# The variance of a layer norm: 256-column products and a transposition, or the squares as stationary operand and one moving column

## The chip, the cores and the metric

The kernel runs on one core of one Trainium2 chip. The metric is device time in microseconds, from the start to the end of one execution. A core has TensorE (products, "PE" in the profile, its weight loads "PEld"), VectorE ("DVE"), ScalarE ("ACT"), GpSimd ("POOL") and SyncE ("SP", which only issues transfers here).

## The reference, cut to what matters

A language-model tower over 8 sequences of 256 tokens with 256 channels: token embedding, a global causal attention, and then six layers of a local attention and a gated feed-forward network. The feed-forward network starts with a layer norm, and so does what follows the global attention.

```python
def _layernorm(x, axis=-1, eps=1e-05):
    m = jnp.mean(x, axis=axis, keepdims=True)
    v = jnp.var(x, axis=axis, keepdims=True)
    return (x - m) / jnp.sqrt(v + eps)
...
def ffn_layer(x, g, bln, W1, b1, W2, b2):
    mu = x.mean(-1, keepdims=True)
    var = ((x - mu) ** 2).mean(-1, keepdims=True)
    xn = (x - mu) / jnp.sqrt(var + 1e-05) * g + bln
    hg = xn @ W1 + b1
    a, gate = jnp.split(hg, 2, -1)
    return a * jax.nn.gelu(gate, approximate=False) @ W2 + b2
for i in range(DEPTH):
    x = attn_layer(shift_tokens(x), Wqkv[i], q_scale[i], k_scale[i], Wo[i]) + x
    x = ffn_layer(shift_tokens(x), ln_g[i], ln_b[i], W1[i], b1[i], W2[i], b2[i]) + x
```

## The kernel before

All sequences stay in on-chip memory with the channels on the partitions: two halves of 128 channels (KD = 2) by 256 tokens, which are two tiles of 128 tokens (TT = 2). The program is written engine by engine; each engine runs its own list of instructions in order and waits on semaphores. The loop runs over "bodies". A body `b` holds up to four pieces of work of different sequences: the projections of sequence s (`b.q`, twelve chunks, `project`), the attention of sequence s-1 (`b.a`), the layer norm and the first half of the feed-forward network of sequence s-2 (`b.f`), and the second half of that of sequence s-3 (`b.d`, `down`). A stage has eight sequences; there are one global stage and six layers, 56 bodies with a layer norm in all, and a short tail in which the pieces run out one after the other. `global_step` and `local_step` give the order in each engine, written by hand. Products that must be precise but fast split their operands into a rounded part and a rest (lines 478 to 480, 593 to 596, 645 to 647); the layer norm's own products are plain f32.

The layer norm of one body, in order of its dependences:

- TensorE, `ln_mean` (line 606): products of `onesN` (all entries 1/256) as stationary operand with the 256 tokens of each half as moving operand. The mean of each token stands in every partition of `O[:, 0:SEQ]`.
- VectorE, `centre` (line 1306): `xf` = x - mean. ScalarE, `squares` (line 963): `sqF` = `xf` squared, 128x512.
- TensorE, `ln_var` (line 613): the same sum over `sqF` into `O[:, SEQ:2*SEQ]`.
- VectorE, `variance` (line 1311): adds 1e-5 over all 128x256 into `var`, which is the first half of `sqF`.
- TensorE, `ln_turn` (line 620): two transpositions of `var`, so that the tokens stand on the partitions.
- VectorE, `root` (line 1168, the line of the helper `copy`): copies one column of each tile to `rt`, 128x2.
- GpSimd, `root` (line 1587): `ry` = `rt` to the power -1/2, 128x2.
- TensorE, `ln_spread` (line 627): two transpositions of `ry`, spread over 128 columns, back to `O[:, SEQ:2*SEQ]`.
- VectorE, `normalise` (line 1321): `xf` times that.

In a layer's body TensorE runs project 0, `ln_var`, project 1, `ln_turn`, project 2, the transpositions of the probabilities (`turn_ps`, line 550), `ln_spread`. In a global body it runs `ln_var`, the scores (lines 533 and 525), `ln_turn`, `turn_ps`, project 3, `ln_spread`. On VectorE the add stands behind the scaling of the probabilities (`scale_p`, line 1266) and ahead of `rotate(b, 0)`; the copy stands behind that rotation in a layer's body and behind the second one in a global body. The semaphore `v_ln` counts VectorE's four steps of a layer norm (`N_LN`), `pe_ln` TensorE's four.

Of the kernel before, what the change touches and what calls it, by code (L numbers as in the profile page):

```python
# [30 lines left out]
P = 128  # L31
KD = DIM // P
# [19 lines left out]

N_NEWTON = 11
N_LN = 4

Stage = namedtuple("Stage", "kind seq layer")

# [47 lines left out]
def tower_kernel(nc, ids, emb_w, emb_u, wq, wk, wv, bqkv, wo, bo, l_wqkv, l_qk_scale, l_wo, l_par,  # L106
# [7 lines left out]
    with ctx:  # L114
# [71 lines left out]

        xf = sb("xf", [P, KD, SEQ])
        sqF = sb("sqF", [P, KD, SEQ])
        var = sqF[:, 0, :]

        ry = sb("ry", [P, TT])
        rt = sb("rt", [P, TT])
# [258 lines left out]
        def _(pe):  # L451
# [157 lines left out]
            def ln_var(b):  # L609

                pe.wait_ge(a_sq, b.n_ln + 1)
                for k in range(KD):
                    last = mm(O[:, SEQ:2 * SEQ], onesN[:, :], sqF[:, k, :], start=(k == 0), stop=(k == KD - 1))
                last.then_inc(pe_ln, 1)

            def ln_turn(b):

                pe.wait_ge(v_ln, N_LN * b.n_ln + 2)
                for t in range(TT):
                    last = nc.tensor.transpose(O[:, t * P:(t + 1) * P], var[:, t * P:(t + 1) * P], idf[:, :])  # L620
                last.then_inc(pe_ln, 1)

            def ln_spread(b):
# [50 lines left out]
            def global_step(b):  # L674

                turn_qk(b, 0)
                project(b, 0)
                scores(b, 0)
                turn_qk(b, 1)
                if b.f:  # L680
                    ln_mean(b)
                project(b, 1)
                project(b, 2)
                if b.f:
                    ln_var(b)
                scores(b, 1)
                if b.f:
                    ln_turn(b)
                turn_ps(b, 0)
                project(b, 3)  # L690
                if b.f:
                    ln_spread(b)
                turn_qk(b, 2)
                project(b, 4)
                values(b, 0)
                scores(b, 2)
                turn_ps(b, 1)
                project(b, 5)
                values(b, 1)
                turn_qk(b, 3)  # L700
                project(b, 6)
                scores(b, 3)
                turn_ps(b, 2)
                project(b, 7)
                values(b, 2)
                project(b, 8)
                out_project(b, (0, 1, 2, 3))
                project(b, 9)
                turn_ps(b, 3)
                out_project(b, (4, 5))  # L710
                values(b, 3)
                project(b, 10)
                project(b, 11)
                out_project(b, (6, 7))

            def local_step(b):

                ffn = b.f is not None and b.f.kind == "L"
                if b.a:
                    turn_qk(b, 0)  # L720
                if b.d:
                    down(b, 0)
                if b.a:
                    scores(b, 0)
                    turn_qk(b, 1)
                if b.f:
                    ln_mean(b)
                if b.d:
                    down(b, 1)
                if b.q:  # L730
                    project(b, 0)
                if b.f:
                    ln_var(b)
                if b.q:
                    project(b, 1)
                if b.f:
                    ln_turn(b)
                if b.q:
                    project(b, 2)
                if b.a:  # L740
                    turn_ps(b, 0)
                if b.f:
                    ln_spread(b)
                if b.a:
                    scores(b, 1)
                if b.q:
                    project(b, 3)
                if b.a:
                    values(b, 0)
                if b.q:  # L750
                    project(b, 4)
                if b.a:
                    turn_qk(b, 2)
                if ffn:
                    up(b, 0)
                    up(b, 1)
                    up(b, 2)
                if b.a:
                    turn_ps(b, 1)
                    scores(b, 2)  # L760
                if b.q:
                    project(b, 5)
                if b.a:
                    values(b, 1)
                if ffn:
                    up(b, 3)
                if b.a:
                    turn_qk(b, 3)
                if b.q:
                    project(b, 6)  # L770
                if ffn:
                    up(b, 4)
                if b.q:
                    project(b, 7)
                if b.a:
                    turn_ps(b, 2)
                    scores(b, 3)
                    values(b, 2)
                if ffn:
                    up(b, 5)  # L780
                if b.q:
                    project(b, 8)
                    project(b, 9)
                if b.a:
                    out_project(b, (0, 1, 2, 3))
                    turn_ps(b, 3)
                    out_project(b, (4, 5))
                    values(b, 3)
                if b.q:
                    project(b, 10)  # L790
                    project(b, 11)
                if b.a:
                    out_project(b, (6, 7))
# [45 lines left out]
        def _(act):  # L839
# [119 lines left out]

            def squares(b):  # L960
                act.wait_ge(v_ln, N_LN * b.n_ln + 1)
                act.wait_ge(pe_ln, 4 * b.n_ln)
                f(sqF[:, :, :], xf[:, :, :], ACT.Square).then_inc(a_sq, 1)

            def gelus(b, slot):
# [174 lines left out]
        def _(dve):  # L1140
# [159 lines left out]

            def centre(b):
                n = b.n_ln
                dve.wait_ge(pe_ln, 4 * n + 1)
                dve.wait_ge(a_sq, n)
                for k in range(KD):
                    last = v.tensor_tensor(xf[:, k, None, :], residual(b.f, k), O[:, None, 0:SEQ], ALU.subtract)
                last.then_inc(v_ln, 1)

            def variance(b):
                dve.wait_ge(pe_ln, 4 * b.n_ln + 2)  # L1310
                v.tensor_scalar(var[:, :], O[:, SEQ:2 * SEQ], 1e-5, None, ALU.add).then_inc(v_ln, 1)

            def root(b):

                dve.wait_ge(pe_ln, 4 * b.n_ln + 3)
                copy(rt[:, :], O[:, 0:SEQ:P]).then_inc(v_ln, 1)

            def normalise(b):
                n = b.n_ln
                dve.wait_ge(pe_ln, 4 * n + 4)  # L1320
                v.tensor_tensor(xf[:, :, :], xf[:, :, :], O[:, None, SEQ:2 * SEQ].to_broadcast((P, KD, SEQ)),
                                ALU.mult).then_inc(v_ln, 1)
                dve.wait_ge(v_ln, N_LN * (n + 1))
                if b.f.kind == "G":
                    copy(xT[:, :, ds(b.f.seq, 1), 1:SEQ + 1], xf[:, :, None, :]).then_inc(v_xn, 1)
# [72 lines left out]
            def global_step(b):  # L1398

                take_rest(b)  # L1400
                add_global(b)
                evac_k(b, 0)
                maxima(b, 0)
                if b.f:
                    centre(b)
                evac_q(b, 1)
                evac_k(b, 1)
                if b.q.kind == "L":
                    layer_tables(b)
                rotate(b, 0)  # L1410
                scale_p(b, 0)
                if b.f:
                    variance(b)
                rotate(b, 1)
                if b.f:
                    root(b)
                maxima(b, 1)
                if b.f:
                    normalise(b)
                evac_q(b, 2)  # L1420
                evac_k(b, 2)
                rotate(b, 2)
                scale_p(b, 1)
                evac_o(b, 0)
                rotate(b, 3)
                norms(b, 0)
                maxima(b, 2)
                evac_q(b, 3)
                evac_k(b, 3)
                scale_p(b, 2)  # L1430
                evac_o(b, 1)
                rotate(b, 4)
                maxima(b, 3)
                rotate(b, 5)
                scale_p(b, 3)
                evac_o(b, 2)
                rotate(b, 6)
                rotate(b, 7)
                norms(b, 1)
                evac_o(b, 3)  # L1440

            def local_step(b):
# [22 lines left out]
                    layer_tables(b)  # L1465
                if b.q:
                    rotate(b, 0)
                if b.f:
                    root(b)
                if b.q:  # L1470
                    rotate(b, 1)
                if b.f:
# [109 lines left out]
        def _(pool):  # L1582
            p = nc.gpsimd

            def root(b):
                pool.wait_ge(v_ln, N_LN * b.n_ln + 3)
                p.tensor_tensor(ry[:, :], rt[:, :], minus_half[:, 0:1].to_broadcast((P, TT)), ALU.pow).then_inc(g_root, 1)  # L1587

            def chunk(slot):
# [150 lines left out]
```

## Time and profile before

| what | value |
|---|---|
| median of 3 runs | 3364.34 us (3364.24 to 3364.39) |
| the profiled execution | 3368.2 us |
| its span, first to last instruction | 3366.4 us |
| TensorE, products busy | 3179.6 us, 94% |
| TensorE, weight loads busy | 2753.8 us, 82% |
| VectorE busy | 2749.1 us, 82% |
| ScalarE busy | 2306.5 us, 69% |
| GpSimd busy | 1823.5 us, 54% |
| mean granted clock of TensorE | 0.992 |

Times in the profile are microseconds from the span's first instruction unless they are marked ns. A record of TensorE begins when its operand starts to stream and ends when the last result has left the array, so that records overlap; the weight load of a product is a record of its own on "PEld". The profile stems from one execution, and the times shown ahead of it from others.

### The profile page before, as it was taken

The numbers are of one execution on the slowest core, as the hardware profiler recorded it, in microseconds if no ns is written. First come the engines' busy times: TensorE is split into PE (matmuls) and PEld (weight loads), VectorE is DVE, ScalarE is ACT, GpSimd is POOL, SyncE is SP. The second block draws the span as 40 slices with busy tenths as digits, with TensorE's granted clock in tenths as the row PEclk, the third lists the DMA queues.
The fourth block names the chain that finished last, engine by engine and source line by source line (L and its number), as shares of the span: only waits on it lengthen the run. The fifth ranks groups of instructions, "written<-read, shape, count | busy, mean of one in ns | idle before, by whom it ended". The sixth has DMA issues, their size and how long they took to land.

```text
span 3366.4 us, 86707 instructions
## 1 busy us (share of the span) xinstructions
PE 3179.6 (94%) x28608; PEld 2753.8 (82%) x28608; DVE 2749.1 (82%) x8032; ACT 2306.5 (69%) x6773; POOL 1823.5 (54%) x1101
## 2 busy tenths in 40 slices
PE   3899998899999999999999999999999999999997
PEld 2777777788888888888888888888888888888886
DVE  6787878888888888888888888888888888888874
ACT  2566667767677767677676767676776768676763
POOL 5311124755567565666555675656665556755550
PEclk9999999999999999999999999999999999999998
DMA  4000011000010000100000110001000001100001
GB/s 116 4 5 6 4 35 48 1 1 0 7 37 31 10 0 0 43 14 27 1 0 13 31 33 8 0 0 43 14 27 1 0 7 37 35 6 0 0 0 51
DMA packets 45098, 58.79 MB, mean 17 GB/s; under 512 B 15632, under 2 KB 32012, under 8 KB 44696
## 3 DMA queue, kind: packets, MB, share of 16 engines
q1 hardware_dynamic: 43288, 51.11, 4.9%
q0 software_dynamic: 1536, 4.20, 0.5%
q8 instruction: 151, 2.47, 0.3%
q14 instruction: 123, 1.01, 0.1%
HBM read 51.10 MB, written 4.19 MB: 16 GB/s over the span
## 4 chain that ended last, share of the span: by engine, by line
PE 61%; DVE 16%; ACT 11%; issue 10%; ACTq 0%; DMA 0%; DVEq 0%; POOL 0%; POOLq 0%; SPq 0%
PE A L657 7%; PE A L478 7%; PE A L480 6%; PE A L479 6%; PE T L498 4%; PE O L570 3%; PE S L525 3%; PE T L550 3%; DVE t L1288 3%; ACT Pr L927 3%; PE S L593 3%; PE S L595 3%; PE S L596 3%; DVE Pr L1266 2%; DVE qr L1284 2%
## 5 line engine op out<-in xcount | busy, mean ns | idle before, releaser
L1595 POOL TENSOR_TENSOR qr<-qr,t 128x512 f32<-128x512 f32 x448 | 604.0, 1349 | 960.5 <-DVE t L1288 960.5
L927 ACT ACTIVATE Pr<-Pr,nm 128x128 f32<-128x128 f32 x1536 | 594.5, 388 | 253.1 <-DVE nm L1227 252.6
L478 PE MATMUL A<-Wh,xsh 128*128 128x512 f32 x1344 | 581.0, 432 | 11.0 <-DVE xT L1388 9.9
L479 PE MATMUL A<-Wl,xsh 128*128 128x512 f32 x1344 | 534.7, 398 | 0.0
L480 PE MATMUL A<-Wh,xsl 128*128 128x512 f32 x1344 | 534.4, 398 | 0.0
L1604 POOL TENSOR_TENSOR rn<-ssq,minus_half 128x32 f32<-128x32 f32 x96 | 520.7, 5424 | 0.0
L1616 POOL TENSOR_TENSOR qr<-qr,rn 128x512 f32<-128x512 f32 x384 | 446.5, 1192 | 7.5
L1266 DVE TENSOR_TENSOR Pr<-Pr,rr 128x512 f32<-128x512 f32 x448 | 434.8, 1010 | 7.7
L1227 DVE CUSTOM_DVE_ANT_0 Pr<-S,mk 128x128 f32<-128x128 f32 x1792 | 402.3, 283 | 22.2 <-issue 21.9
L1288 DVE TENSOR_TENSOR t<-raw,tab 128x512 f32<-128x512 f32 x448 | 404.8, 903 | 0.0
L1284 DVE TENSOR_TENSOR qr<-raw,tab 128x512 f32<-128x512 f32 x448 | 367.4, 820 | 9.4 <-ACT raw L860 9.3
L937 ACT ACTIVATE PT<-T 128x512 f32<-128x512 f32 x448 | 245.9, 597 | 172.4 <-PE T L550 171.1
L859 ACT ACTIVATE sq<-A 128x512 f32<-128x512 f32 x384 | 225.8, 588 | 155.8 <-PE A L480 148.5
L478 PEld LDWEIGHTS A<-Wh,xsh 128*128 128x128 f32 x1344 | 255.1, 190 | 75.8 <-issue 17.6
L1587 POOL TENSOR_TENSOR ry<-rt,minus_half 128x2 f32<-128x2 f32 x56 | 39.0, 697 | 503.7 <-DVE rt L1168 503.7
L480 PEld LDWEIGHTS A<-Wh,xsl 128*128 128x128 f32 x1344 | 255.3, 190 | 61.0
L570 PE MATMUL O<-PT,V 128*64 128x128 f32 x1792 | 284.3, 296 | 16.5 <-ACT PT L937 16.5
L860 ACT ACTIVATE raw<-A 128x512 f32<-128x512 f32 x448 | 262.8, 588 | 44.5 <-PE A L480 38.1
L479 PEld LDWEIGHTS A<-Wl,xsh 128*128 128x128 f32 x1344 | 255.8, 190 | 41.7
L927 ACT ACTIVATION_READ_ACCUMULATOR Pr<-Pr,nm 128x1 f32 x1536 | 287.4, 187 | 0.0
L550 PE MATMUL T<-idf,Pr 128*128 128x128 f32 x1792 | 239.8, 275 | 28.7 <-DVE Pr L1266 14.5
L657 PE MATMUL A<-G,W 128*128 128x256 f32 x1152 | 266.0, 381 | 0.7 <-DVE G L1349 0.7
(160 smaller groups left out, 8593.2 us busy)
## 6 DMA issues: line engine op xcount, KB each, us to landing
Wraw<-in_l_wqkv SPq DMA_DIRECT2D x72, 256.0 KB, 3.0
W1raw<-in_l_w SPq DMA_DIRECT2D x6, 1408.0 KB, 6.0
Wo<-in_l_wo SPq DMA_DIRECT2D x6, 1024.0 KB, 5.6
W<-in_l_w SPq DMA_DIRECT2D x6, 640.0 KB
kept<-hT SPq DMA_DIRECT2D x8, 256.0 KB, 2.5
qr<-kept SPq DMA_DIRECT2D x1, 2048.0 KB, 7.8
tab<-in_tab_l SPq DMA_DIRECT2D x6, 256.0 KB, 3.3
Wraw<-in_wq SPq DMA_DIRECT2D x4, 256.0 KB, 5.8
```

The source lines that it names most:

```text
L478: mm(ps[:, :], xsh[:, k, toks], Wh[:, k, kind, cols], start=(k == 0 and b.q.kind == "L"), stop=False)
L479: mm(ps[:, :], xsh[:, k, toks], Wl[:, k, kind, cols], start=False, stop=False)
L480: last = mm(ps[:, :], xsl[:, k, toks], Wh[:, k, kind, cols], start=False, stop=(k == KD - 1))
L657: last = mm(A[1][:, o * SEQ:(o + 1) * SEQ], W2[:, m, o * P:(o + 1) * P], G[:, m, :], start=(m == 0), stop=(m == MT - 1))
L927: last = f(x, x, ACT.Exp, bias=nm[:, u % 2, i:i + 1], scale=-1.0, accum_out=rs[:, u % 2, i:i + 1])
L1227: return v.tensor_tensor_reduce(to, of, mask, -1.0, 3e38, ALU.add, ALU.min, least_to)
L1266: v.tensor_tensor(x, x, r[:, :, a, :, None].to_broadcast((P, 2, TT, P)), ALU.mult).then_inc(v_p, 1)
L1284: v.tensor_tensor(qr[:, t, kind, half * HALF:(half + 1) * HALF].rearrange("p (h d) -> p h d", d=DH), r.rearrange("p (h d) -> p h d", d=DH) ...
L1288: v.tensor_tensor(t2[:, slot % 2, :].rearrange("p (h x d) -> p h x d", x=2, d=32), r.rearrange("p (h x d) -> p h x d", x=2, d=32)[:, :, :: ...
L1595: p.tensor_tensor(chunk(slot), chunk(slot), t2[:, slot % 2, :], ALU.add).then_inc(g_add, 1)
L1604: p.tensor_tensor(rn[:, half, :], ssq[:, half, :], minus_half[:, 0:1].to_broadcast((P, 4 * 8)), ALU.pow).then_inc(g_rn, 1)
L1616: p.tensor_tensor(x, x, rn[:, half, i * 8:(i + 1) * 8, None].to_broadcast((P, 8, DH)), ALU.mult).then_inc(g_rot, 1)
```

## The change

The squares become the stationary operand and one column of `onesN` (all 1/256) the moving one. One product gives, for a tile of 128 tokens, the sum over 128 channels with the tokens on the partitions: a 128x1 output. Four products (two halves, two tiles) fill the two columns `O[:, SEQ:SEQ+2]`. The transposition `ln_turn` and the copy `root` on VectorE go; the add of 1e-5 has 128x2 elements and writes `rt` directly. `v_ln` then counts three steps and `pe_ln` three.

```diff
-N_LN = 4
+N_LN = 3
...
-        var = sqF[:, 0, :]
...
                 pe.wait_ge(a_sq, b.n_ln + 1)
                 for k in range(KD):
-                    last = mm(O[:, SEQ:2 * SEQ], onesN[:, :], sqF[:, k, :], start=(k == 0), stop=(k == KD - 1))
-                last.then_inc(pe_ln, 1)
-
-            def ln_turn(b):
-
-                pe.wait_ge(v_ln, N_LN * b.n_ln + 2)
-                for t in range(TT):
-                    last = nc.tensor.transpose(O[:, t * P:(t + 1) * P], var[:, t * P:(t + 1) * P], idf[:, :])
+                    for t in range(TT):
+                        last = mm(O[:, SEQ + t:SEQ + t + 1], sqF[:, k, t * P:(t + 1) * P], onesN[:, 0:1],
+                                  start=(k == 0 and t == 0), stop=(k == KD - 1), skip_group_check=True)
                 last.then_inc(pe_ln, 1)
...
             def variance(b):
-                dve.wait_ge(pe_ln, 4 * b.n_ln + 2)
-                v.tensor_scalar(var[:, :], O[:, SEQ:2 * SEQ], 1e-5, None, ALU.add).then_inc(v_ln, 1)
-
-            def root(b):
-
-                dve.wait_ge(pe_ln, 4 * b.n_ln + 3)
-                copy(rt[:, :], O[:, 0:SEQ:P]).then_inc(v_ln, 1)
+                dve.wait_ge(pe_ln, 3 * b.n_ln + 2)
+                v.tensor_scalar(rt[:, :], O[:, SEQ:SEQ + TT], 1e-5, None, ALU.add).then_inc(v_ln, 1)
...
             def root(b):
-                pool.wait_ge(v_ln, N_LN * b.n_ln + 3)
+                pool.wait_ge(v_ln, N_LN * b.n_ln + 2)
```

The calls of `ln_turn` and of VectorE's `root` in both kinds of body go, and the counts of the other waits on `pe_ln` follow (4 becomes 3).

## Rows read from the trace of the kernel before

**Rows 1.** The page, part 1: busy us, share of the span, instructions.

```profile
PE 3179.6 (94%) x28608; PEld 2753.8 (82%) x28608; DVE 2749.1 (82%) x8032; ACT 2306.5 (69%) x6773; POOL 1823.5 (54%) x1101
```

**Rows 2.** Busy time by stretches: PE, PEld, DVE, ACT, POOL, clock, DMA share, GB/s.

```profile
170.00:640.00 470.00, 423.77 (x3768) 353.26 (x3767) 382.89 (x1326) 309.79 (x1036) 155.31 (x105) 0.99 0.06 18
640.00:1060.00 420.00, 412.12 (x3799) 360.11 (x3797) 354.29 (x1009) 303.92 (x874) 248.02 (x147) 1.00 0.04 12
```

**Rows 3.** TensorE's waits: who waited for whom, us in total, times, longest.

```profile
PE T L550 <- DVE Pr L1266: 14.5, 21, 2.1
PE O L620 <- DVE sqF L1311: 13.7, 10, 3.2
```

**Rows 4.** Busy time in one body of a layer, columns as in rows 2.

```profile
2247.90:2304.20 56.30, 55.97 (x516) 49.24 (x515) 46.65 (x136) 40.03 (x117) 31.62 (x19) 1.00 0.00 0
```

**Rows 5.** TensorE's timeline, first and last usual body: start, us, instruction.

```profile
693.29 0.60 PE L613 MATMUL O<-sqF,onesN 128*128 128x256 f32 x2
...
3226.94 0.60 PE L613 MATMUL O<-sqF,onesN 128*128 128x256 f32 x2
```

**Rows 6.** TensorE's timeline around the variance in one usual body.

```profile
2247.62 0.40 PE L480 MATMUL A<-Wh,xsl 128*128 128x512 f32 x1
2247.85 1.03 PE L613 MATMUL O<-sqF,onesN 128*128 128x256 f32 x4
...
2248.95 0.39 PE L479 MATMUL A<-Wl,xsh 128*128 128x512 f32 x1
...
2249.88 0.39 PE L480 MATMUL A<-Wh,xsl 128*128 128x512 f32 x1
...
2250.56 0.39 PE L479 MATMUL A<-Wl,xsh 128*128 128x512 f32 x1
```

**Rows 7.** The weight loads' timeline behind the transposition.

```profile
2250.22 0.19 PEld L478 LDWEIGHTS A<-Wh,xsh 128*128 128x128 f32 x1
2250.33 0.19 PEld L479 LDWEIGHTS A<-Wl,xsh 128*128 128x128 f32 x1
```

**Rows 8.** TensorE's timeline at the values of that body.

```profile
2255.24 0.39 PE L480 MATMUL A<-Wh,xsl 128*128 128x512 f32 x1
...
2255.83 0.22 PE L575 MATMUL O<-PT,Vm 128*64 128x64 f32 x1
...
2255.88 0.22 PE L575 MATMUL O<-PT,Vm 128*64 128x64 f32 x1
```

**Rows 9.** The weight loads' timeline there.

```profile
2255.56 0.13 PEld L570 LDWEIGHTS O<-PT,V 128*64 128x64 f32 x1 [0.36 <-issue]
```

**Rows 10.** Groups by form, weight loads: busy us, mean ns, idle before.

```profile
L525 PEld LDWEIGHTS S<-kT,qT 64*64 64x64 f32 x7168 | 194.4, 133 | 33.2 <-issue 10.7
...
L613 PEld LDWEIGHTS O<-sqF,onesN 128*128 128x128 f32 x224 | 42.0, 191 | 13.7 <-ACT sqF L963 6.2
```

**Rows 11.** VectorE's timeline around the variance in the usual body.

```profile
2248.92 0.42 DVE L1311 TENSOR_SCALAR sqF<-O 128x256 f32<-128x256 f32 x1 [0.50 <-PE O L613]
...
2251.16 0.15 DVE L1168 TENSOR_SCALAR rt<-O 128x2 f32<-128x2 f32 x1
...
2252.63 1.76 DVE L1288 TENSOR_TENSOR t<-raw,tab 128x512 f32<-128x512 f32 x1
```

**Rows 12.** GpSimd's timeline there.

```profile
2251.39 0.69 POOL L1587 TENSOR_TENSOR ry<-rt,minus_half 128x2 f32<-128x2 f32 x1 [7.61 <-DVE rt L1168]
```

**Rows 13.** TensorE's timeline in one global body.

```profile
405.96 0.44 PE L620 MATMUL O<-idf,sqF 128*128 128x128 f32 x2 [1.42 <-DVE sqF L1311]
...
417.14 1.04 PE L550 MATMUL T<-idf,Pr 128*128 128x128 f32 x6 [0.69 <-DVE Pr L1266]
```

**Rows 14.** VectorE's timeline in the last body with a layer norm.

```profile
3326.83 0.16 DVE L1168 TENSOR_SCALAR rt<-O 128x2 f32<-128x2 f32 x1 [0.53 <-PE O L620]
```

**Rows 15.** TensorE's timeline there.

```profile
3327.82 0.43 PE L627 MATMUL O<-idf,ry 128*128 128x128 f32 x2 [1.03 <-POOL ry L1587]
```

**Rows 16.** Busy time by stretches, columns as in rows 2.

```profile
1975.90:1979.30 3.40, 2.04 (x38) 1.68 (x39) 3.40 (x5) 2.64 (x5) 2.93 (x2) 0.93 0.02 5
...
1978.70:1982.20 3.50, 3.50 (x20) 2.23 (x13) 3.46 (x20) 2.62 (x9) 2.27 (x3) 0.51 0.00 0
```

More of the change, by code:

```diff
@@ L686, in global_step @@
                 scores(b, 1)
-                if b.f:
-                    ln_turn(b)
                 turn_ps(b, 0)
@@ L735, in local_step @@
                     project(b, 1)
-                if b.f:
-                    ln_turn(b)
                 if b.q:
@@ L961, in squares @@
                 act.wait_ge(v_ln, N_LN * b.n_ln + 1)
-                act.wait_ge(pe_ln, 4 * b.n_ln)
+                act.wait_ge(pe_ln, 3 * b.n_ln)
                 f(sqF[:, :, :], xf[:, :, :], ACT.Square).then_inc(a_sq, 1)
@@ L1302, in centre @@
                 n = b.n_ln
-                dve.wait_ge(pe_ln, 4 * n + 1)
+                dve.wait_ge(pe_ln, 3 * n + 1)
                 dve.wait_ge(a_sq, n)
@@ L1309, in variance @@
             def variance(b):
-                dve.wait_ge(pe_ln, 4 * b.n_ln + 2)
-                v.tensor_scalar(var[:, :], O[:, SEQ:2 * SEQ], 1e-5, None, ALU.add).then_inc(v_ln, 1)
-            def root(b):
-                dve.wait_ge(pe_ln, 4 * b.n_ln + 3)
-                copy(rt[:, :], O[:, 0:SEQ:P]).then_inc(v_ln, 1)
+                dve.wait_ge(pe_ln, 3 * b.n_ln + 2)
+                v.tensor_scalar(rt[:, :], O[:, SEQ:SEQ + TT], 1e-5, None, ALU.add).then_inc(v_ln, 1)
             def normalise(b):
                 n = b.n_ln
-                dve.wait_ge(pe_ln, 4 * n + 4)
+                dve.wait_ge(pe_ln, 3 * n + 3)
                 v.tensor_tensor(xf[:, :, :], xf[:, :, :], O[:, None, SEQ:2 * SEQ].to_broadcast((P, KD, SEQ)),
@@ L1414, in global_step @@
                 rotate(b, 1)
-                if b.f:
-                    root(b)
                 maxima(b, 1)
@@ L1467, in local_step @@
                     rotate(b, 0)
-                if b.f:
-                    root(b)
                 if b.q:
```

## The prediction

> **What bounds the kernel now.** The page comes first: TensorE's products are busy for 94% of the span, VectorE for 82% [rows 1]. That is an average over stages, so the second view is the busy time by stretches [rows 2]: in the layers (640 to 3170 us, six stretches like the one shown) the products are busy for 98%, in the global stage for 424 of 470 us. The third is TensorE's waits [rows 3]: VectorE held up the transposition of the variance (line 620) 10 times, 13.7 us in all, and that of the probabilities 21 times.
>
> The fourth is one body of the usual kind, 2247.9 to 2304.2 us: TensorE is busy for 55.97 of its 56.30 us, VectorE for 46.65 [rows 4]. Of the 56 bodies with a layer norm 38 look like this in TensorE's timeline, from 693 to 3227 us [rows 5]; eight others of the layers, mostly where a layer starts, have longer stalls, two are the tail, and eight are global. In a usual body, time is what TensorE spends from the start of one product to the start of the next. It is not the sum of their durations, since products overlap: four of line 613 show 1.03 us together. So I price by distances between starts.
>
> **What goes on TensorE.** The last product of one projection starts at 2247.62, the variance's first 0.23 us later, and the second product of the next projection at 2248.95 [rows 6]. That is 1.33 us, with two of the projection's own distances of 0.233 in it. The variance's four passes (two products, each f32 one in two passes) hold TensorE for 0.86 us, 0.215 each. Likewise 2249.88 to 2250.56, less 0.467, gives 0.215 us for the two transpositions. Together 1.08 us a body go.
>
> **What comes on TensorE.** Two halves of the channels times two tiles of tokens are four products; at two passes each, eight pairs of a 128-column weight load and a one-column pass. The streaming is next to nothing, so the load is the price. No row shows this operation. The nearest: behind the second transposition two loads of 128 columns start at 2250.22 and 2250.33 [rows 7], so one of them is far enough after 0.11 us for its product to start. In the values' products, passes of 64 columns on loads of 64 columns start 0.05 us apart, 2255.83 and 2255.88 [rows 8]. A load of 64 columns lasts 133 ns and one of 128 columns 191 ns [rows 10]: 58 ns for 64 columns more, again 0.11 for 128. All three lead to 0.109 us a pair and 0.87 us for eight. The first load hides behind the projection before it, but that of the next projection, hidden today, is exposed.
>
> The lower end is 0.105 us, as far as two decimals of these rows allow; nothing lets such a load pass faster. The upper end is a pair with no overlap: 0.19 us, the whole load record [rows 10], or 0.20. The latter is 0.11 plus the 0.09 that TensorE loses where the tile's shape changes, between 2255.24 plus 0.233 and the next load at 2255.56 [rows 8, 9]. I take 0.109, because the rows with the same load and tile shape show it. A usual body then saves 1.08 - 0.87 = 0.21 us. At 0.135 us a pair it saves nothing: the margin is 26 ns.
>
> The Trainium skill, "Perfetto Trace Analysis", section "Matmuls" under "Optimizing Tensor Performance", speaks against this change: larger matmuls are more efficient than smaller ones, when possible. Rows 6 show how far that goes here: a pass of 256 columns costs 0.215 us, and a small pair is expected at half of it. By the rule alone I would expect a loss; by the rows 0.21 us a body is gained.
>
> The Trainium skill, "TensorE: Matmul & The Clock Gate", section "The mechanism" in Part 3, says that a load overlaps running products only if it goes to other row groups. Rows 6 and 7 disagree: loads of all 128 rows stand between projection products that stay 0.23 us apart. By that rule each of today's four long passes would also cost its load, 4 x (0.215 + 0.107) = 1.29 us (an estimate with that page's formula for a load), and the gain would be larger.
>
> **What goes on VectorE and GpSimd.** The 256-column add lasts 0.42 us, the two-column copy 0.15 us [rows 11]. The new add has the copy's shape, so one instruction of 0.15 us stays, and 0.27 to 0.42 us a body goes, as far as their ends overlap the next starts; I take 0.33. In the usual body VectorE is idle for 9.6 of 56.3 us [rows 4], which hides it, and it is worth nothing. Queued behind the add are the rotations, which come earlier, and GpSimd's root, which can follow the add at about 2249.15 instead of 2251.39 [rows 12]. Nobody waits for the root in this body, so this too is worth nothing. GpSimd's sums, which queue behind the root, then meet other VectorE instructions than now; one of those takes 1.76 us at 2252.63 [rows 11] where its fellows take 0.7. With 9.6 us idle I charge nothing; without that cover it would be up to 1.1 us a body. No DMA, no wait of SP and no instruction of ScalarE is moved.
>
> **The other bodies.** In a global body the transposition waits 1.42 us for the add, which stands behind the scaling of the probabilities [rows 13]. That wait goes. What is late next is again VectorE: TensorE waits 0.69 us at 417.14 for its next scaling. Only what VectorE saves arrives there: 0.33 us in seven bodies, 2.3 us. In the eight layer bodies with stalls I take half of 0.21, 0.8 us in all. In the tail nothing covers the chain: the copy waits 0.53 us for the transposition, and the spread 1.03 us for the root [rows 14, 15]. Without add (0.42) and transposition (0.53) as they are, the last body is 0.95 us shorter; the one before still has turned probabilities in between, 0.6 (a guess between 0 and 0.95). Together 1.5 us.
>
> **The sum.** 38 x 0.21 = 8.0, plus 0.8, 2.3 and 1.5, is 12.6 us. The profiled execution took 3368.2 us (span 3366.4) and would take 3355.6. The runs' median, 3364.34, lies 3.9 below it; less 12.6 it is 3351.7. I say 3352.
>
> **The rivals.**
>
> *Pairs at about 0.135 us.* A fixed cost of some 25 ns shows that a longer stream hides today. For it: no row has a pass shorter than its load at one tile shape. Against it: the 64-column passes at 0.05. The usual bodies give nothing, the rest some 4: 3360, no measurable change. 18%.
>
> *Slower: load and pass take turns, 0.19 to 0.20 us a pair.* Eight cost 1.52 to 1.6 us against 1.08, so 46 to 48 layer bodies lose 0.44 to 0.52 each, 20 to 25 us, against 3.8 gained elsewhere: 3380 to 3385. It is slower by 0.2% from 0.16 us a pair on. For it: the 0.09 us lost at a change of tile shape [rows 8, 9]. Against it: rows 7. 10%.
>
 Such a fall costs half of 3.5 us, some 1.7 us. It takes 8 more of them to eat the gain and 11 to be slower by 0.2%; one or two more or fewer are likely anyway. 5% for 3375.
>
> *The global stage keeps all*: 1.42 us in each of seven bodies instead of 0.33, 8 us more, 3344. Against it: rows 13. 9%.
>
> *The layers swallow it*, by a ring through ScalarE and VectorE that is as long as TensorE's own work: 3360. For it: TensorE does have 0.3 us of waiting in the body [rows 4]. 5%.
>
> **How the numbers follow.** The forecast has 53%. A measurement of this kernel can tell about 0.2%, 6.7 us, from no change, so faster is below 3357.6 and slower above 3371. Faster: 53 + 9 = 62%. Same: 18 + 5 = 23%. Slower: 10 + 5 = 15%. The range 3345 to 3367 holds the forecast with pairs of 0.105 to 0.12 us and one or two falls of the clock either way, the cases of no change, and part of the larger gain; it leaves the slower ones out. The likeliest case alone reaches from 3346 to 3357.
>
> **What would show it.** In the profile after: eight passes with outputs of 128x1 for the variance, 0.11 us apart; a usual body of 56.1 instead of 56.3 us; an add of 0.15 us; in global bodies a wait longer than 0.69 us ahead of the probabilities' transposition; in the last body a spread whose wait no longer holds a transposition. VectorE's busy time falls by some 56 x 0.42 = 24 us. The prediction is wrong if the passes stand further apart than 0.13 us, if the usual body doesn't get shorter, or if more stretches show the lower clock.

## The result

| | before | after |
|---|---|---|
| median of the runs, us | 3364.36 (4 runs, 3364.24 to 3364.42) | 3335.13 (4 runs, 3334.14 to 3335.93) |
| ratio of after to before | | 0.991, 95% interval 0.9898 to 0.9922 |
| span of the profiled execution, us | 3366.4 | 3332.3 |

The changed kernel is 29.2 us (0.9%) faster. The direction was predicted, the size was not: 12.6 us were forecast, and 3335 lies below the range.

The page of the changed kernel, part 1, beside [rows 1]: VectorE's busy time fell by 47.6 us, twice the 24 us of instructions taken out.

```profile
PE 3150.5 (95%) x28720; PEld 2747.1 (82%) x28720; DVE 2701.5 (81%) x7976; ACT 2306.7 (69%) x6773; POOL 1808.6 (54%) x1101
```

Its groups of instructions, by form. The second fence has the same three sums and products in the kernel before.

```profile
L1576 POOL TENSOR_TENSOR qr<-qr,t 128x512 f32<-128x512 f32 x448 | 585.0, 1306 | 1063.3 <-DVE t L1278 1063.3
L1274 DVE TENSOR_TENSOR qr<-raw,tab 128x512 f32<-128x512 f32 x448 | 378.7, 845 | 9.3 <-ACT raw L850 9.3
L1278 DVE TENSOR_TENSOR t<-raw,tab 128x512 f32<-128x512 f32 x448 | 361.5, 807 | 0.0
L613 PEld LDWEIGHTS O<-onesN,sqF 128*128 128x128 f32 x448 | 58.0, 191 | 9.2 <-ACT sqF L953 4.6
L613 PE MATMUL O<-onesN,sqF 128*128 128x1 f32 x448 | 53.4, 240 | 2.9 <-ACT sqF L953 2.9
```

```profile
L1595 POOL TENSOR_TENSOR qr<-qr,t 128x512 f32<-128x512 f32 x448 | 604.0, 1349 | 960.5 <-DVE t L1288 960.5
L1288 DVE TENSOR_TENSOR t<-raw,tab 128x512 f32<-128x512 f32 x448 | 404.8, 903 | 0.0
L1284 DVE TENSOR_TENSOR qr<-raw,tab 128x512 f32<-128x512 f32 x448 | 367.4, 820 | 9.4 <-ACT raw L860 9.3
```

The rotation's product `t`, which the diff doesn't touch, takes 807 ns on average instead of 903: 43 us less. `qr` takes 11 us more, GpSimd's sum 19 us less. Two engines met differently.

**The usual body.** The mean's product begins a body. TensorE's timeline of it, before and then after:

```profile
2242.99 1.03 PE L606 MATMUL O<-xT,onesN 128*128 x4
2299.33 1.03 PE L606 MATMUL O<-xT,onesN 128*128 128x256 f32 x4
```

```profile
2224.87 1.03 PE L605 MATMUL O<-xT,onesN 128*128 x4
2280.68 1.03 PE L605 MATMUL O<-xT,onesN 128*128 128x256 f32 x4
```

From start to start it was 56.34 us (56.33 in the trace's finer digits) and is 55.81. The body saves 0.52 us, not 0.21. Here is all of the 34.1 us between the two spans, worked out from such distances for each body; the last two columns belong to experiments told below:

| bodies | count | changed kernel | only transpositions back (3) | before, first sum later (10) |
|---|---|---|---|---|
| global stage | 7 | -0.3 | -0.3 | 0.0 |
| layers, usual (56.3 us before) | 25 | 13.1 | 7.6 | 8.3 |
| layers, others (57.7 to 60.5 us before) | 20 | 17.6 | 14.4 | 20.9 |
| the last body and the end | | 2.4 | 0.6 | 0.9 |
| start and change of stage | | 1.3 | 0.6 | 0.3 |
| sum (us less than before) | | 34.1 | 22.9 | 30.4 |

Of these 34.1 us 4.8 are chance: the profiled execution of before lay 3.8 us above its median, that of after 1.0 below.

TensorE's timeline at the new variance, which answers to [rows 6]:

```profile
2229.49 0.39 PE L479 MATMUL A<-Wh,xsl 128*128 128x512 f32 x1
2229.72 0.94 PE L613 MATMUL O<-onesN,sqF 128*128 128x1 f32 x8
2230.53 0.48 PE L477 MATMUL A<-Wh,xsh 128*128 128x512 f32 x1
2230.85 0.39 PE L478 MATMUL A<-Wl,xsh 128*128 128x512 f32 x1
```

From 2229.49 to 2230.85 it is 1.36 us; less two distances of 0.233 that is 0.89 for eight pairs, 0.112 each. Against 1.08 us before, TensorE saves 0.19 us a body: the forecast's 0.21, within what two decimals can tell. The eight pairs themselves cost 0.03 us more than the four long passes (0.89 against 0.86); what is gained is the 0.22 us of the transpositions. So 0.33 us a body came from elsewhere.

**Where the other 0.33 us was.** The chain of work of the kernel before, asked for 2247.6 to 2266 us, followed back from its end (start, us, what):

```profile
2250.80 0.60 ACT raw L860
...
2252.03 0.68 DVE qr L1284
2252.72 1.42 DVE t L1288
...
2254.32 0.69 DVE xf L1321
...
2257.46 1.26 ACT Pr L927 x7
...
2259.78 1.10 ACT L942
...
2261.66 0.60 ACT raw L860
...
2262.31 0.38 PE A L645
```

It leaves TensorE at 2250.3 and comes back at 2262.31. ScalarE copies the projection out, VectorE rotates it (`qr`, `t`), normalises (`xf`) and takes maxima, ScalarE does the exponentials (line 927), a table load (line 942) and the next copy of a projection. So this is a ring: for 12.0 us of a body it runs through ScalarE and VectorE, for the rest through TensorE. For that copy's bank the third tile of `up` waits (line 645). TensorE's timeline there, before:

```profile
2261.98 0.28 PE L647 MATMUL A<-xnh,W1l 128*128 128x256 f32 x1
2262.31 0.38 PE L645 MATMUL A<-xnh,W1h 128*128 128x256 f32 x1
2262.53 0.29 PE L646 MATMUL A<-xnl,W1h 128*128 128x256 f32 x1
```

The neighbours of `up` stand 0.11 us apart, these two 0.33 and 0.22. That is the whole 0.33 us. It hides from the busy time, since the record of 2261.98 ends at 2262.26 (the profile models these ends), 0.05 us ahead of the next start.

The link that is too long is `t`, 1.76 us from 2252.63 [rows 11]. GpSimd's timeline of the kernel before, right behind its root [rows 12]:

```profile
2252.06 1.78 POOL L1595 TENSOR_TENSOR qr<-qr,t 128x512 f32<-128x512 f32 x1
```

It took 0.5 us more than its fellows, too: `qr` held it until 2252.71. It ends at 2253.84, and `t` at 2254.39, about one product's own time later. Now the changed kernel: GpSimd, then VectorE.

```profile
2230.94 0.70 POOL L1568 TENSOR_TENSOR ry<-rt,minus_half 128x2 f32<-128x2 f32 x1 [5.35 <-DVE rt L1301]
2233.20 1.27 POOL L1576 TENSOR_TENSOR qr<-qr,t 128x512 f32<-128x512 f32 x1 [1.56 <-DVE t L1278]
```

```profile
2232.43 0.69 DVE L1278 TENSOR_TENSOR t<-raw,tab 128x512 f32<-128x512 f32 x1
...
2233.93 1.10 DVE L1274 TENSOR_TENSOR qr<-raw,tab 128x512 f32<-128x512 f32 x1
2234.95 0.68 DVE L1278 TENSOR_TENSOR t<-raw,tab 128x512 f32<-128x512 f32 x1
```

The root comes earlier and no longer pushes the sum back by 0.7 us. The sum now starts ahead of the second `qr` and costs it 0.42 us; the `t` behind it takes 0.68. The chain is 0.65 us shorter: from the start of the second projection's last product to the end of the copy that `up` waits for it is 11.72 us now and was 12.38. TensorE alone sets the body.

The Trainium skill, "SBUF — State Buffer", section "Who interferes with whom", says that a VectorE instruction with two inputs in SBUF contends with a GpSimd instruction that reads SBUF, that the port pair which they share is an exclusive lock, and that the order of issue decides who blocks. These rows agree: `t` and `qr` end 0.55 us behind the sum's end, and `t` took 1.07 us more than its fellows.

### The profile page after: what moved, and what is told of

Read it like the earlier page. It is cut to its first block, busy times and chain, and to the rows that moved or that the text cites. A ratio compares the mean times of both kernels' runs of the same rounds, so it can differ in the third digit from the quotient of the medians.

```text
span 3332.3 us, 86878 instructions
## 1 busy us (share of the span) xinstructions
PE 3150.5 (95%) x28720; PEld 2747.1 (82%) x28720; DVE 2701.5 (81%) x7976; ACT 2306.7 (69%) x6773; POOL 1808.6 (54%) x1101
## 4 chain that ended last, share of the span: by engine, by line
PE 70%; DVE 13%; issue 8%; ACT 7%; DMA 0%; POOL 0%; DVEq 0%; ACTq 0%; POOLq 0%; SPq 0%
PE A L477 8%; PE A L479 7%; PE A L478 7%; PE A L651 7%; PE T L497 5%; PE S L524 4%; PE O L569 4%; PE T L549 4%; PE S L592 3%; PE S L594 3%; PE S L595 3%; PE S L639 2%; DVE Pr L1256 2%; PE O L574 2%; DVE t L1278 2%
## 5 line engine op out<-in xcount | busy, mean ns | idle before, releaser
L1576 POOL TENSOR_TENSOR qr<-qr,t 128x512 f32<-128x512 f32 x448 | 585.0, 1306 | 1063.3 <-DVE t L1278 1063.3
L477 PE MATMUL A<-Wh,xsh 128*128 128x512 f32 x1344 | 570.2, 424 | 10.7 <-DVE xT L1373 9.6
L1274 DVE TENSOR_TENSOR qr<-raw,tab 128x512 f32<-128x512 f32 x448 | 378.7, 845 | 9.3 <-ACT raw L850 9.3
L1278 DVE TENSOR_TENSOR t<-raw,tab 128x512 f32<-128x512 f32 x448 | 361.5, 807 | 0.0
L569 PE MATMUL O<-PT,V 128*64 128x128 f32 x1792 | 283.7, 295 | 22.9 <-ACT PT L927 16.3
L1269 DVE TENSOR_REDUCE ssq<-sq 128x8 f32<-128x512 f32 x384 | 260.2, 678 | 24.2 <-ACT raw L850 23.1
```

Of the source, the lines that this page charges most:

```text
L477: mm(ps[:, :], xsh[:, k, toks], Wh[:, k, kind, cols], start=(k == 0 and b.q.kind == "L"), stop=False)
L569: mm(to[:, 0:P], V[:, 0, cols], p[:, 0, :], start=True, stop=True)
L1278: v.tensor_tensor(t2[:, slot % 2, :].rearrange("p (h x d) -> p h x d", x=2, d=32), r.rearrange("p (h x d) -> p h x d", x=2, d=32)[:, :, :: ...
L1576: p.tensor_tensor(chunk(slot), chunk(slot), t2[:, slot % 2, :], ALU.add).then_inc(g_add, 1)
```

## The experiments

Theory A: a body lasts as long as the longer of two things, TensorE's own work (56.0 us before, 55.8 after) and the ring with the chain through ScalarE and VectorE in it (56.33 before). The chain was the longer one because GpSimd's first sum held up VectorE's `t`; the change shortened both. Rivals: the chain is shorter because VectorE has two instructions less (B), or all of it is TensorE's (C). A time in the words "usual body" is again a distance between two starts of the mean's product near 2240 us. A ratio is against the kernel before, run again beside each group of experiments (medians 3364.4 to 3366.4 us).

**1. The root as late as before.** Edit of the changed kernel:

```diff
             def root(b):
+                if b.q:
+                    pool.wait_ge(v_rot, 8 * b.n_q + (2 if b.a.kind == "G" and b.q.kind == "G" else 1))
                 pool.wait_ge(v_ln, N_LN * b.n_ln + 2)
```

> The changed kernel, but GpSimd's root also waits for the rotation behind which it stood before (the first in a layer's body, the second in a global one). Nothing is left out. Theory A (order on GpSimd): of the 0.52 us that a usual body lost, 0.31 came because the root no longer delays GpSimd's first sum into VectorE's second rotation; so the usual body goes from 55.81 back to about 56.12 us, and the kernel to 3346 us (38 x 0.31 = 12 us more than 3335). Theory B (VectorE's saved instructions give the 0.31) and theory C (TensorE alone): usual body stays 55.81, 3335 us, since neither TensorE nor VectorE gets work back.

Measured: 3366.39 us, ratio 1.0 (0.999 to 1.001). The whole gain goes. GpSimd's timeline and VectorE's:

```profile
2249.89 0.70 POOL L1570 TENSOR_TENSOR ry<-rt,minus_half 128x2 f32<-128x2 f32 x1 [7.63 <-DVE t L1278]
2250.56 1.77 POOL L1578 TENSOR_TENSOR qr<-qr,t 128x512 f32<-128x512 f32 x1
```

```profile
2251.12 1.76 DVE L1278 TENSOR_TENSOR t<-raw,tab 128x512 f32<-128x512 f32 x1
```

The 1.76 us is back, and the usual body takes 56.35 us. TensorE's timeline at the third tile of `up`:

```profile
2260.35 0.28 PE L641 MATMUL A<-xnh,W1l 128*128 128x256 f32 x1
2260.80 0.38 PE L639 MATMUL A<-xnh,W1h 128*128 128x256 f32 x1 [0.18 <-ACT raw L850]
```

I had expected a body of 56.12 us, the two savings as a sum. They are not a sum: with the chain the longer one, TensorE's saving is worth nothing. The transpositions stood beside the chain, and without them TensorE only waits longer, 0.45 us from start to start here instead of 0.33. B and C fall, since VectorE and TensorE do here what they do in the changed kernel.

**2. Before without the root.** Edit of the kernel before; the power on GpSimd is left out:

```diff
-                pe.wait_ge(g_root, b.n_ln + 1)
+                pe.wait_ge(v_ln, N_LN * b.n_ln + 3)
...
-                if b.f:
-                    root(b)
```

> The kernel before without GpSimd's root: the power -1/2 is left out, and the spread takes an old value (TensorE waits for the copy in its place), so the normalisation is by another factor. TensorE and VectorE keep all instructions. Theory A: the first sum starts 0.7 us earlier and misses the second rotation, the usual body falls from 56.33 to about 56.02 us, the kernel from 3364 to about 3352. Theories B and C: no change in the usual body, 3362 to 3364 us (only the tail's chain is shorter by 1.4 us).

Measured: 3352.54 us, ratio 0.9956 (0.994 to 0.9973); usual body 56.00 us, as A has it. That the kernel's time meets the forecast of 3352 is luck, since the usual bodies gave 8.3 us and not 12, the other bodies of the layers 16.8, and the global stage took 10.7 back. Six of its seven bodies were 1.5 to 1.9 us longer: the granted clock fell once in each, 0.96 on average from 170 to 640 us against 0.99 [rows 2]. Why it fell there stays open.

**3. The transpositions back.** Edit of the changed kernel, in the local bodies behind project 1 (the call is left out here):

```diff
+            def again(b):
+                pe.wait_ge(v_ln, N_LN * b.n_ln + 2)
+                for t in range(TT):
+                    nc.tensor.transpose(O[:, t * P:(t + 1) * P], idf[:, :], idf[:, :])
```

> The changed kernel with two transpositions of the identity, behind the second projection of each layer body (48 of them), where those of the variance stood; nobody uses them. Theory A: in the changed kernel TensorE alone sets the usual body, so it gets the 0.215 us back, 56.03 us, and the kernel is at 3344 to 3346 us. If the chain through ScalarE and VectorE still sets it (theory B), the two are hidden: 55.81 us and 3335.

Measured: 3345.1 us, ratio 0.994 (0.9923 to 0.9956); usual body 56.03 us, 0.22 more. TensorE's work counts in full in the changed kernel, since nothing is longer. The table shows it by groups of bodies.

**4. VectorE's work back.** Edit of the changed kernel (a 256-column add and a 2-column copy whose results nobody reads, at the old places; the calls are left out here):

```diff
+                v.tensor_scalar(sqF[:, 0, :], O[:, 0:SEQ], 1e-5, None, ALU.add)
                 v.tensor_scalar(rt[:, :], O[:, SEQ:SEQ + TT], 1e-5, None, ALU.add).then_inc(v_ln, 1)
...
+            def again(b):
+                copy(evar[:, :], esum[:, 0, :])
```

> The changed kernel with VectorE's work of before put back as dummies: an add over 128x256 ahead of the small one (0.42 us) and a copy of 128x2 where the copy stood. Nobody uses them. Theory A: VectorE waits 0.37 and 0.20 us for ScalarE ahead of the two sums of squares, which hides them: usual body 55.8 to 55.9 us, 3335 to 3339 us. Theory B: they stand in the chain, the usual body is at 56.12 us, and the kernel at 3347.

Measured: 3343.01 us, ratio 0.9933 (0.9916 to 0.995). The usual body stays at 55.81 us: there VectorE's two instructions are worth nothing, as forecast, and B falls once more. The kernel's 3343 us is above the 3335 to 3339 expected: the 8 us lie in the global bodies (0.35 us each) and in the other bodies of the layers (5.8 us, four falls of the clock against one among them).

**5. Every pair twice.** Edit: the two loops of the variance run two times.

```diff
+                for turn in range(2):
                     for k in range(KD):
...
```

> The changed kernel with the variance's four products made twice (the second set overwrites the first with the same values). It measures the price of a pair of load and one-column pass. If a pair costs the 0.112 us by which the records are spaced, a usual body goes from 55.81 to 56.70 us, and the kernel by 48 x 0.9 = 43 us to 3378 us, up to 3386 if the global bodies keep it too. If part of the price is only in the records, it is less; at the 0.069 us a pair that 0.52 us of gain would mean with TensorE alone setting the body, the body is at 56.36 and the kernel at 3361 to 3366.

Measured: 3376.64 us, ratio 1.0032 (1.0021 to 1.0044); usual body 56.70 us, 0.89 more for eight pairs: 0.112 each. The 1.08 us that went pay for pairs of up to 0.135 us.

**6. 64 moving columns in place of one.**

```diff
-                        last = mm(O[:, SEQ + t:SEQ + t + 1], sqF[:, k, t * P:(t + 1) * P], onesN[:, 0:1],
+                        last = mm(O[:, SEQ + 64 * t:SEQ + 64 * t + 64], sqF[:, k, t * P:(t + 1) * P], onesN[:, 0:64],
...
```

> The changed kernel with 64 equal moving columns instead of one (outputs of 128x64, of which one column is read). If the weight load sets the price of a pair, 53 ns of streaming hide behind the next load: 55.81 us a usual body, 3335 us. If streaming and load add up, eight times 0.053 are 0.43 us more: 56.24 and 3355.

Measured: 3334.61 us, ratio 0.9913 (0.9896 to 0.9929), usual body 55.81 us. One column costs as much as 64: the price is not the streaming's, which leaves the load (VectorE's add still reads one column of each tile).

**7. The root late in the global bodies alone.**

```diff
+                if b.q and b.q.kind == "G":
+                    pool.wait_ge(v_rot, 8 * b.n_q + 2)
```

> The changed kernel, but in the global bodies alone GpSimd's root waits for the second rotation, as it stood before. With the root late in all bodies the global ones ran 0.26 to 0.33 us shorter each than before, with the root early 0.06 to 0.10 longer. If it is the place of GpSimd's two sums that holds VectorE's two-column minimum, global bodies lose 0.35 us each, the kernel 2.4 us: 3332.5. If it was something else in that kernel, 3335.

Measured: 3334.6 us, ratio 0.9917 (0.9899 to 0.9934). The seven global bodies now take 1.7 us less than before in all instead of 0.3 more. VectorE's timeline of the changed kernel, and below it that of this run, show what is gone:

```profile
407.88 1.16 DVE L1234 TENSOR_TENSOR nm<-nm,nx 128x2 f32<-128x2 f32 x1
...
410.34 0.16 DVE L1234 TENSOR_TENSOR nm<-nm,nx 128x2 f32<-128x2 f32 x1
```

```profile
406.53 0.85 DVE L1234 TENSOR_TENSOR nm<-nm,nx 128x2 f32<-128x2 f32 x1
```

A minimum of two columns takes 1.16 us, because GpSimd's second sum runs until 409.03. In the kernel before it took 0.76, and in this run 0.85. So what VectorE saved in a global body was lost to a collision. Over the kernel the 2 us can't be told apart: they were given back at the change of stage.

**8. One pass.** On top of 7, the squares and the ones in the type f32r, which takes one pass a product, with two moving columns:

```diff
+        sqR = sb("sqR", [P, KD, SEQ], f32r)
+        onesR = sb("onesR", [P, 2], f32r)
...
-                        last = mm(O[:, SEQ + t:SEQ + t + 1], sqF[:, k, t * P:(t + 1) * P], onesN[:, 0:1],
+                        last = mm(O[:, SEQ + 2 * t:SEQ + 2 * t + 2], sqR[:, k, t * P:(t + 1) * P], onesR[:, :],
...
```

> The same, and the squares and the ones are rounded to the one-pass format (f32r), with two equal moving columns: four pairs instead of eight. The sum of squares loses precision, nothing is left out. TensorE's share of a usual body falls by 4 x 0.112 = 0.45 us. In the changed kernel the chain through ScalarE reaches TensorE 0.41 us ahead of need (evacuation at 18.66, product at 19.07 us of the body), so 0.4 arrives: 55.4 us, 38 to 46 bodies of it, 16 to 18 us, and 2.4 in the global ones: 3315 us. If the chain is closer than that, 3325 or more.

Measured: 3338.5 us, ratio 0.9921 (0.9904 to 0.9937), usual body 55.80 us: far from the 55.4 expected. TensorE was 0.26 us ahead behind the variance and not 0.45, since the next projection stood 0.30 us behind the last pair (run 12 tells of that wait), and it lost the 0.26 in `up`. Its timeline there, the first and the last of five products in a row:

```profile
2244.54 0.28 PE L642 MATMUL S<-xnl,W1h 128*128 128x256 f32 x1
...
2245.01 0.28 PE L643 MATMUL S<-xnh,W1l 128*128 128x256 f32 x1
```

That is 0.47 us for four distances: neighbours stand 0.118 us apart where the changed kernel has 0.113. The two new tiles had moved `xnh` and `xnl`; by the sizes of the tiles ahead of them they now start 32 bytes past a multiple of 64.

**9. The same with the new tiles last**, so that no older tile moves.

> The kernel of the run before it (squares and ones in the type f32r, two moving columns, one pass, so 4 pairs in place of 8; the root later in the global bodies), with its two new tiles allocated behind all others, so that every older tile lies where it does in the changed kernel. In the last run TensorE was 0.26 us ahead of the changed kernel behind the variance and lost it in `up` and `project`, instruction by instruction: the 62 neighbours of `up` stood 0.1229 us apart on average, against 0.1192 us. Theory A: that is the place of the moving operands xnh and xnl, which the new tiles had pushed to an address that is 32 bytes past a multiple of 64; here the neighbours stand 0.1192 us apart again, and the usual body takes 55.81 - 4 x 0.112 = about 55.4 us (55.35 to 55.55), some 10 to 15 us less over the kernel: 3320 to 3327 us. Rival B: a ring of waits through VectorE (maxima, exps, scale_p, add_ffn, project 1) holds the body at 55.8 whatever TensorE saves: 55.8 us a body and 3333 to 3339 us, with a wait of TensorE that grows.

Measured: 3334.33 us, ratio 0.9905 (0.989 to 0.992), usual body 55.72 us. The neighbours of `up` are back at 0.113 us, but two of them stand 0.21 us apart: the wait for ScalarE's copy has returned at the same tile, since GpSimd's sum now falls on `qr` for longer (1.32 us). A was wrong in 0.3 us here. The kernel's time falls into B's range, and the body between the two. Run 12 splits the 0.3: 0.15 us are this collision, 0.2 another wait.

**10. Before, with one wait more.** Nothing of the layer norm is changed:

```diff
             def add_turned(b, slot):
-                pool.wait_ge(v_rot, 8 * b.n_q + slot + 1)
+                pool.wait_ge(v_rot, 8 * b.n_q + (2 if b.q.kind == "L" and slot == 0 else slot + 1))
```

> The kernel before, with one wait more and nothing else: in the local bodies GpSimd starts its first rotated sum only when VectorE has also done the second chunk's `t` (2252.63 in the trace of before), not when it has done the first. The sum then starts some 1.3 us later and can no longer hold up that `t`. Theory A (GpSimd's sum holds VectorE's product, the chain through ScalarE and VectorE sets the body): the `t` takes 0.69 us in place of 1.76, the chain is about 1.07 us shorter and TensorE alone sets the body: 56.33 -> 56.02 us, 38 x 0.31 = 12 us less: 3350 to 3355 us, although nothing but a wait was added. Rival B (the collision is not what the body waits for, or the delayed sums hold up another instruction on the same chain as much): the usual body stays at 56.33, or gets longer, and the time is that of before or above it.

Measured: 3339.33 us, ratio 0.9922 (0.9908 to 0.9935): 25 us faster by a wait. VectorE's timeline, GpSimd's, and the two starts of a body:

```profile
2234.21 0.68 DVE L1284 TENSOR_TENSOR qr<-raw,tab 128x512 f32<-128x512 f32 x1
2234.81 0.69 DVE L1288 TENSOR_TENSOR t<-raw,tab 128x512 f32<-128x512 f32 x1
```

```profile
2235.57 2.54 POOL L1595 TENSOR_TENSOR qr<-qr,t 128x512 f32<-128x512 f32 x2 [1.30 <-DVE t L1288]
```

```profile
2225.17 0.81 PE L606 MATMUL O<-xT,onesN 128*128 x3
...
2281.17 0.81 PE L606 MATMUL O<-xT,onesN 128*128 128x256 f32 x3
```

`t` takes 0.69 us, the body 56.00: TensorE alone. That is the direct proof of A. It moved more than the 12 us expected. The 25 usual bodies gave 8.3 us, but the 20 other bodies of the layers gained 1.04 us each; among them the clock fell four times before and not once here. So most of what the change brought could be had without it.

**11. One tile of 8 bytes more** in the changed kernel, ahead of `ry`:

```diff
+        room = sb("room", [P, TT])
         ry = sb("ry", [P, TT])
```

> The changed kernel with one unused tile of 8 bytes a partition (32 are set aside for it) ahead of ry, rt and bG: no instruction differs, but all tiles behind it, xnh and xnl among them, lie 32 bytes further on, at 32 past a multiple of 64. Theory A (the place of the moving operand has a price): the 62 neighbours of `up` stand 0.1229 us apart on average in place of 0.1192, the usual body takes 55.81 + 0.2 = 56.0 us, and the kernel some 8 to 11 us more: 3343 to 3347 us. Rival B (the price came from the f32r squares or the fewer pairs, not from the place): 55.81 us a body and 3335 us.

Measured: 3345.15 us, ratio 0.9938 (0.9923 to 0.9953), usual body 56.03 us. Again the first and the last of five products of `up` in a row, again 0.47 us apart:

```profile
2246.83 0.28 PE L641 MATMUL S<-xnl,W1h 128*128 128x256 f32 x1
...
2247.30 0.28 PE L642 MATMUL S<-xnh,W1l 128*128 128x256 f32 x1
```

Not one instruction differs, and the kernel is 10 us slower than the changed one. Of all products of a usual body only those that stream `xnh` or `xnl` stand further apart (0.1229 us on average over the 62, against 0.1192, as expected). The price is that of the operand's place.

**12. One pass, tiles last, and the first sum later** (9 and 10 together).

> The kernel with one pass, 4 pairs and the tiles last, and with it the later first sum of GpSimd in the local bodies. In the kernel without that wait the usual body took 55.71 us: TensorE was 0.26 us ahead of the changed kernel behind the variance and stood at the third tile of `up`, and ahead of that GpSimd's first sum (1.27 us) had stretched VectorE's second `qr` to 1.32 us. Theory A (that collision is the chain): `qr` takes 0.69 us again, TensorE alone sets the body, 55.81 - 4 x 0.112 = about 55.4 us, and the kernel takes 38 x 0.33 = 12 us less than 3334, that is 3319 to 3326 us. Rival B (another wait of TensorE, or the ring through scale_p and add_ffn, comes next): 55.6 to 55.75 us a body and 3328 to 3335 us.

Measured: 3315.9 us (5 runs, 3312.88 to 3317.26), ratio 0.9851 (0.9838 to 0.9864): 1.5% faster than before, the best of all, and below both ranges: the other bodies of the layers gained 27 us against before, where the changed kernel's gained 18. The usual body takes 55.57 us, not 55.4. TensorE's timeline at the variance, and VectorE's:

```profile
2217.66 0.39 PE L481 MATMUL A<-Wh,xsl 128*128 128x512 f32 x1
2217.89 0.50 PE L615 MATMUL O<-onesR,sqR 128*128 128x2 f32 x4
2218.44 0.50 PE L479 MATMUL A<-Wh,xsh 128*128 128x512 f32 x1
```

```profile
2217.51 0.87 DVE L1375 SCALAR_TENSOR_TENSOR xT<-A,par,xT 128x256 f32 x2
```

The last of the four pairs starts 0.29 us ahead of the next projection, where the pairs themselves stand 0.11 apart. The projection needs the bank that VectorE's add of the feed-forward frees at 2218.38. Those 0.18 us are the ring that was rival B of this run: it holds part of the body, not all.

**13. The changed kernel with the first sum later.**

> The changed kernel with the one wait that made the kernel before 25 us faster (GpSimd's first sum behind the second `t`, local bodies only), and nothing else. Theory A (in the changed kernel TensorE alone sets the usual body, and the collision costs only where VectorE is behind): 55.81 us a usual body as without the wait; the bodies at the start of the layers 0.2 to 0.3 us shorter, 8 to 12 of them, and perhaps one fall of the clock less: 3329 to 3334 us. Rival B (nothing is left of the collision): 3334 to 3336 us. Rival C (the sum, started later, now holds up something else): above 3336 us.

Measured: 3331.75 us, ratio 0.9901 (0.9886 to 0.9916); usual body 55.81 us, unchanged; the first bodies of the layers gain 0.3 to 0.6 us more each, although the clock fell three times in the layers against once in the changed kernel. Beside 10 this run gives what the change to the layer norm is worth once the collision is out of both kernels: 3339.33 - 3331.75 = 7.6 us, and 0.19 us in each usual body. The ratios differ by 0.2%, about their uncertainty; the body's 0.19 us is the surer number.

## Why the prediction was wrong

**The step that failed** is the one on VectorE and GpSimd: "With 9.6 us idle I charge nothing". I had the row of 1.76 us and knew that GpSimd's sum would move, but priced it by VectorE's idle share. Idle time elsewhere in the body does not cover an instruction on a chain, and this one was on the chain that set the body. It was worth 0.33 us in each of 25 usual bodies and more in the other bodies of the layers, 25 us over the kernel, as run 10 shows with nothing but this removed. In the terms of the sum, the usual bodies gave 13.1 us and not 8.0, and the other bodies of the layers 17.6 and not 0.8.

**Behind it** lies an earlier step: that TensorE alone bounds the usual body, read from 55.97 busy of 56.30 us [rows 4]. The missing 0.33 us looked like rounding, and it was the answer. I named it only under *the layers swallow it*, as a threat. The ring with this chain in it was 0.33 us longer than TensorE's own work in the kernel before; the change shortened it by 0.65 us, so it swallowed nothing. That the saving of TensorE counts only when the chain gets shorter too is run 1: with the root as late as before, the kernel with the new variance is no faster at all. Had the moved root met the sums as before, the forecast of 12.6 us would have been too high, not too low.

**What goes and comes on TensorE** was right: 0.112 us a pair against 0.109, 0.19 us a body against 0.21. Run 6 shows that the streaming doesn't set it. The rival of 0.135 us and that of 0.19 us fall. The loss that the prediction drew from the Trainium skill's sentence on larger matmuls ("Perfetto Trace Analysis", section "Matmuls") did not come: the small pairs took 0.03 us more than the long passes, and the transpositions that went were worth 0.22.

**The count of bodies** was too simple. Only 25 take 56.33 us; 20 more of the layers take 57.7 to 60.5 and gained 0.88 us each, not half of 0.21. They have the same collision (a `t` of 1.74 to 1.77 us at the start of a layer too), and 5.4 us of their 17.6 go with three falls of the clock fewer: four such stretches stood in the layers before, near 1979, 2023, 2443 and 2487 us, one stands there after, near 2005. The three bodies that had a fall before and none after gained 2.1 to 2.4 us where their fellows at the layer before gained 0.6 to 0.7. *The clock falls more often* had the wrong sign in these two profiles. One profile each can't show that the change did it: the falls may be the 4.8 us of chance, and their number changed from run to run (none in 10, two in 3, six in 8). What decides it stays open.

**The global bodies** were wrong: -0.05 us each, not 0.33. The transposition's wait [rows 13] is gone, as told. What came next is in TensorE's timeline after:

```profile
414.03 1.13 PE L532 MATMUL S<-kT,qz 128*128 128x128 f32 x8 [1.03 <-DVE kT L1207]
...
416.94 0.33 PE L549 MATMUL T<-idf,Pr 128*128 128x128 f32 x1 [0.75 <-DVE Pr L1256]
```

VectorE, which these waits end with, had its 0.33 us and lost it to GpSimd's second sum (run 7). It is the same failed step.

**The tail** gained 2.4 us instead of 1.5. TensorE's timeline of the last body after, beside [rows 15]:

```profile
3292.21 0.95 PE L613 MATMUL O<-onesN,sqF 128*128 128x1 f32 x8
3294.26 0.43 PE L621 MATMUL O<-idf,ry 128*128 128x128 f32 x2 [1.09 <-POOL ry L1568]
```

From the variance to the spread it is 2.05 us now; before it was 3.01 us. The 0.95 us for the last body was right, and the body ahead of it gained 0.95 too instead of the guessed 0.6; some 0.5 us more lie behind the last layer norm.

## What to carry to other kernels

A body lasts as long as the longest chain through it, and a saving on the busiest engine counts only down to the next one. Before pricing a change at nothing because an engine has idle time, follow the chain of work backwards through one body, and look at distances between starts rather than at busy time: a stall of 0.33 us in 56.3 was the sign of a collision that cost 25 us. Where GpSimd and VectorE both work on SBUF operands, look for instructions of one shape with two durations; a wait that keeps the two apart can be the cheapest change of all.

## What the runs showed of the hardware

- A VectorE `tensor_tensor` with two SBUF inputs that meets a GpSimd sum waits until the sum ends: 1.76 us in place of 0.69 for 128x512 (it ends 0.55 us behind the sum), 1.16 in place of 0.16 for 128x2. It is the time of the sum that counts, not the size of what waits.
- A load of 128 f32 columns with a pass of 1 or of 64 columns costs TensorE 0.112 us (the variance after, runs 5 and 6).
- Moving operands of 256 f32r columns that start 32 bytes past a multiple of 64 (by the sizes of the tiles) cost 0.118 us a product in place of 0.113: 10 us over this kernel (runs 8 and 11).
